# A graph convolution with slice attention: the mean's shift moved to the front of VectorE's round

### Which function is being tuned?

```python
edge_index = jnp.stack([src, dst])                      # 50000 edges, sorted by dst
x = x + gnn(_layernorm(x), W1, b1, W2, b2, edge_index)  # two graph convolutions, 50000 x 256
x = x + ffn(_layernorm(x)[None], ...)[0]

def ffn(x, ...):                                        # 8 heads of 64 channels, 64 slices
    fx_mid = heads(x @ W_fx + b_fx)
    x_mid = heads(x @ W_x + b_x)
    slice_weights = softmax((x_mid @ W_slice + b_slice) / temp, axis=-1)
    slice_token = einsum('bhnc,bhng->bhgc', fx_mid, slice_weights) / (slice_weights.sum(2) + 1e-5)
    # attention among the 64 slices of a head, then back to the rows
    ...
```

### What was edited?

VectorE's instruction for the mean's shift of the tile three ahead now comes ahead of `make_x1`, as the first instruction of its round, or the second where the round begins with the copy of the sources. Before, it came between the statistics (`make_stats`) and the mean (`make_mean`) of the tile four ahead. No instruction is added or removed, and the waits are the same.

```diff
                     farther = shifted_group(m, it, b, RING + 1)
                     if farther is not None:
                         sources(*farther)
+                if later is not None:
+                    make_mean_shift(*later)
                 if far is not None:
                     make_x1(*far)
                 if not last:
@@
                     got_rest(*edges)
                 if far is not None:
                     make_stats(*far)
-                if later is not None:
-                    make_mean_shift(*later)
-                if far is not None:
                     make_mean(*far)
                 make_top(t, par)
```

### What did one profiled run look like?

How to read it: one execution, slowest core, us unless ns; L and a number is a source line. 1 busy time by engine, 2 the same in 40 slices (tenths; PEclk the granted TensorE clock), 3 DMA queues, 4 the chain that set the end, 5 groups by cost and what they waited for, 6 DMA issues and landing times. The chain is left out here.

```text
span 3866.0 us, 101843 instructions
## 1 busy us (share of the span) xinstructions
PE 3719.7 (96%) x21746; PEld 3058.2 (79%) x21747; DVE 3285.1 (85%) x9192; ACT 2238.5 (58%) x7655; POOL 2392.8 (62%) x3170
## 2 busy tenths in 40 slices
PE   5999889999999987999999999999999989999999
PEld 4999878888888875666666666666666679999999
DVE  8999889999999977999999999999999745555555
ACT  1777656666666665666666666666666523333333
POOL 2777678888788856666666666666666423333333
PEclk8999999999999998999999999999999989999999
DMA  2888778888888874444444444444444368888886
GB/s 87 263 262 262 243 229 274 273 276 276 271 274 272 277 236 139 163 163 162 161 152 160 155 163 162 163 157 159 151 161 163 130 219 282 281 278 279 281 279 231
DMA packets 436678, 828.59 MB, mean 214 GB/s; under 512 B 32131, under 2 KB 335491, under 8 KB 411396
## 3 DMA queue, kind: packets, MB, share of 16 engines
q1 hardware_dynamic: 398852, 723.88, 55.4%
q0 software_dynamic: 37632, 102.81, 9.3%
HBM read 465.85 MB, written 360.71 MB: 214 GB/s over the span
## 5 line engine op out<-in xcount | busy, mean ns | idle before, releaser
L1680 PE MATMUL tokens_n<-weights_n,y 128*128 128x512 f32 x1564 | 735.3, 593 | 0.0
L1928 POOL TENSOR_TENSOR o_base<-o_x,b_out 128x256 f32<-128x256 f32 x392 | 276.7, 735 | 473.3 <-DVE o_out L1938 449.2
L1098 PE MATMUL agg_n<-got_n,hot_n 128*128 x2352 | 542.8, 381 | 27.1 <-DMA got_n<-messages,src_now_n 23.3
L1458 POOL TENSOR_TENSOR weights_n<-expd_n,inv_total_n 128x512 f32<-128x512 f32 x392 | 455.3, 1161 | 118.3 <-DVE inv_total_n L1553 118.1
L1919 ACT ACTIVATE o_hi<-o_turned 128x512 fp32r<-128x512 f32 x392 | 234.1, 597 | 502.2 <-PE o_turned L1907 502.2
L1098 PEld LDWEIGHTS agg_n<-got_n,hot_n 128*128 128x128 f32 x2352 | 448.3, 191 | 91.1 <-issue 30.1
L1944 DVE TENSOR_TENSOR o_lo<-o_turned,o_hi 128x512 fp32r<-128x512 f32 x392 | 271.2, 692 | 262.6 <-ACT o_hi L1919 262.6
L1644 PE MATMUL agg_n<-got_hi_n,hot_n 128*128 x1176 | 454.0, 416 | 37.3 <-DVE got_n L1535 37.3
L1419 ACT ACTIVATE expd_n<-logits_n,neg_top_n 128x64 f32<-128x64 f32 x1568 | 463.7, 307 | 0.0
L990 POOL DMA_INDIRECT got_n<-messages,src_now_n x392 | 408.6, 1042 | 85.5 <-issue 56.7
L1441 POOL DMA_INDIRECT got_n<-messages,src_now_n x392 | 399.8, 1020 | 96.0 <-issue 56.9
(11 more groups left out here) (198 smaller groups left out, 10169.7 us busy)
## 6 DMA issues: line engine op xcount, KB each, us to landing
slice_weights<-weights_n SPq DMA_DIRECT2D x98, 1024.0 KB, 4.2
o_weights<-slice_weights SPq DMA_DIRECT2D x98, 1024.0 KB, 5.9
t_rows<-in_x SPq DMA_DIRECT2D x98, 512.0 KB, 4.5
messages<-t_out SPq DMA_DIRECT2D x98, 512.0 KB, 3.2
own_n<-messages SPq DMA_DIRECT2D x98, 512.0 KB, 5.7
base_n<-in_x SPq DMA_DIRECT2D x98, 512.0 KB, 5.0
messages<-out_n SPq DMA_DIRECT2D x98, 512.0 KB, 3.4
z<-base_n SPq DMA_DIRECT2D x98, 512.0 KB, 3.5
```

What stands on the lines that cost most here:

```text
L1098: done = pe.matmul(agg[:, j, :], hot[:, b * SLOTS + j, n, :], got[:, bass.ds(k, 1), :].rearrange("p a d -> p (a d)"), start=n == 0, stop=n ...
L1458: pool.tensor_tensor(heads(weights[:, b, j, :]), heads(expd[:, j % 2, :]), per_head(inv_total[:, j % 2, :]), ALU.mult).then_inc(weights_ok, 1)
L1680: done = pe.matmul(tokens[c][:, :], m.y[0:rows, b % 2, j, c * P:(c + 1) * P], weights[0:rows, b, j, :], start=at == 0, stop=at == last_tile)
```

### How long did it take before?

| | us |
|---|---|
| median of 3 runs (lowest to highest) | 3871.26 (3870.05 to 3872.11) |
| the profiled execution's own time | 3867.97 |
| its span | 3866.0 |
| TensorE busy in the span | 3719.7 (96%) |
| VectorE busy in the span | 3285.1 (85%) |
| ScalarE busy in the span | 2238.5 (58%) |
| GpSimd busy in the span | 2392.8 (62%) |

### Faster or slower?

Change in run time: +5.9%.

The changed kernel takes 4100.11 us (median of 6 runs, 4097.95 to 4100.95) against 3871.94 us for the kernel before in the same session (3870.05 to 3873.3): a ratio of 1.0588, 95% interval 1.0578 to 1.0598. It is 228 us slower. The profiled execution has a span of 4098.2 us.

A forecast was written before the change was run, and what follows sets the result against it. The prediction took TensorE to bound the attention pass narrowly before and VectorE after. 0.84 us over 294 rounds gave 247 us, less some 12 us for existing waits: 3871 + 235 = 4106 us; predicted 4105 us, range 4045 to 4145.

The forecast's parts named there:

- The limit: Attention pass: TensorE sets the pace before, at 4.11 us a tile; VectorE becomes the limit after, at about 4.56 us.
- The slack: VectorE in an ordinary round of the attention pass: 3.72 us beside TensorE's 4.11 us a tile, about 0.4 us to spare.
- The wait: At the round's front the mean's shift waits for GpSimd's scaling of the weights in three rounds of four, 0.84 us net.
- What makes an operation wait: At the round's front: a VectorE operation with two SBUF inputs and a GpSimd operation that reads SBUF exclude each other.
- The size: Attention pass: 0.84 us over 294 of 392 rounds is 247 us, some 12 us of it in existing waits; 235 us added.
- the 12 us taken off: Attention pass: some 12 us of the 247 us go into waits that VectorE has already.
- The other side: Round's front: the small operation gets ahead of GpSimd, y is ready sooner, 17 us saved, 3855 us; faster by over 0.2%: 0.08.

### Why was the prediction right?

The main cause: in three rounds of four the mean's shift now stands where GpSimd is still scaling the softmax weights of a tile, and this VectorE operation, which reads two SBUF tiles, doesn't run beside it. It waits about 0.85 us for 0.14 us of work, VectorE's ordinary round grows from 3.72 to 4.51 us, and the pass grows by 227.7 us.

- The limit. The forecast was that TensorE sets the pace before, narrowly, and VectorE after. VectorE does set it after: TensorE was idle 13.3 of 1300 us before and 103 after.
- The slack. Here a step of the forecast missed, though its time came out. It gave VectorE about 0.4 us of slack, TensorE's 4.11 us for a tile less an ordinary round of 3.72 us. But one round in four takes 4.64 us, as its copy waits, and one in sixteen about 7.0 us: once in each pass of the hardware loop VectorE stands still for up to 3.0 us ahead of the copy (2.86 us before the one at 2334.36), and the profile shows nothing that it waits for. These are the make_x1 at either end of sixteen rounds of the kernel before, and the idle time of the two groups ahead of which VectorE can wait for TensorE, from 1700 to 3000 us:

```profile
2268.76 0.48 DVE L1506 SCALAR_TENSOR_TENSOR x_n<-agg_n,dinv,base_n 128x256 f32<-128x256 f32 x1 [0.35 <-issue]
...
2334.87 0.48 DVE L1506 SCALAR_TENSOR_TENSOR x_n<-agg_n,dinv,base_n 128x256 f32<-128x256 f32 x1 [0.35 <-PE agg_n L1646]
```

```profile
L1559 DVE TENSOR_REDUCE neg_top_n<-logits_n 128x8 f32<-128x512 f32 x316 | 218.4, 691 | 5.7 <-issue 5.4
...
L1506 DVE SCALAR_TENSOR_TENSOR x_n<-agg_n,dinv,base_n 128x256 f32<-128x256 f32 x316 | 150.7, 477 | 6.6 <-issue 5.9 <-PE agg_n L1646 0.7
```

Sixteen rounds take 66.1 us here (65.9 on average in the middle of the pass), 4.1 us for each tile, and VectorE was idle ahead of these two groups for only 12.3 of 1300 us; the rest of its idle time lay ahead of the copy (54.0 us) and between its own statistics and mean (31.2 us). TensorE was held up by VectorE in turn: a tile took it 4.05 us undisturbed (2341.44 to 2345.49), and 5.20 us (2331.98 to 2337.18) when VectorE had stood still and y waited for the mean's shift. So VectorE had almost nothing to give, and the sum was near because it took off 12 us and not that slack: 0.4 us in each of 294 rounds would have taken 118 of its 247 us away. The kernel with the mean's shift behind make_x1 shows the same: its ordinary round takes 4.12 us, which is TensorE's 4.11, and yet it took 3986.66 us, 115 more than the kernel before.

- The wait. The forecast took it from operations that were already waiting in that place: the copy of the source indices, 1.01 us beside GpSimd's scaling and 0.17 us without, and a subtraction of two SBUF tiles. It held: 290 of the 392 mean's shifts last 1.00 us and end 0.01 to 0.03 us after a scaling. An extra product of two SBUF operands in that place, with the mean's shift left where it was, took 788 ns on average and cost 234 us in all (4105.71 against 3871.71 us). An extra reciprocal of one operand took 156 ns and cost 12 us. With GpSimd's scaling cut to an eighth the changed kernel took 3857.4 us.
- What makes an operation wait. It goes with the number of SBUF operands, rather than with the kind of instruction: make_x1 is the same instruction as the mean's shift, but takes one of its tiles from PSUM, and before the change it stood first in that round and took 0.48 us at 2354.36, with the scaling running until 2355.35. All 283 make_x1 of the kernel before that run within a scaling take 0.47 or 0.48 us. This agrees with the Trainium skill, "SBUF — State Buffer", "Who interferes with whom", where a VectorE instruction with two SBUF inputs contends with a GpSimd instruction that reads SBUF, and one with a single SBUF input doesn't, outside the modes that use two ports. The copy here, with one operand, does wait; the same section of the Trainium skill lets copies use such a mode. Which mode the copy ran in, no run here shows.
- The size. The forecast was 0.84 us in 294 rounds, 247 us, less 12 us for waits that VectorE had anyway: 235 us. In the rounds of the timelines, the time from one make_x1 to the next grew by 0.91 us in the round behind the copy (3.66 to 4.57), by 0.79 us in the next two (3.72 to 4.51), and fell by 0.05 us in the last, at whose end the copy waits in both kernels (4.64 to 4.59). That is 2.44 us for four tiles, 0.81 us for each of three, and 239 us for 98 groups; 228 us were measured. The wait was put a little too long. At its old place the mean's shift had cost VectorE nothing: from the statistics to the mean it is 0.57 us in both kernels (2355.55 to 2356.12 before, 2313.29 to 2313.86 after). That the 12 us taken off come near the 11 us between 239 and 228 is luck: the idle time of 12.3 us in 1300 is still 10.9 us after. The 11 us lie at the ends of the pass: sixteen rounds grow by 9.8 us in its middle (65.9 to 75.7), but the first 32 grew by 15.5 us where that rate gives 19.5, and the last 23 by 6.9 where it gives 14.0.
- The other side, that the small operation gets ahead of GpSimd (3855 us), didn't come: in the timeline read here the mean's shift comes up at 2311.31, after the scaling has been started at 2311.08.

### What carries over to other kernels?

Before a VectorE instruction is moved, look at what GpSimd does at its new place: if both read SBUF and VectorE's has two operands there, expect it to pay the rest of GpSimd's operation. Here that was 0.85 us for an operation of 0.14 us. Such a wait isn't listed as one; it hides in the duration (786 ns on average in place of 136, with 0.9 us idle ahead of the mean's shift in 1300 us), so an instruction that has two durations in one trace (here a copy of 0.17 and 1.01 us) tells where the busy places are. Here an operation that took a tile from PSUM (make_x1, 0.48 us) and one with a single operand (a reciprocal, 0.15 us) stood there free of it, though a copy with a single operand did not. And read an engine's slack over a whole pass of the loop, not from an ordinary round: rounds of 3.72 us beside TensorE's 4.11 looked like 0.4 us to spare, and over sixteen rounds there was almost nothing.

### What did the runs show of the hardware that was not expected?

The exclusion goes both ways, and it also shifts GpSimd. The scaling's end keeps to the end of VectorE's operation that makes `hot` from two SBUF tiles: that ends at 2310.84 + 0.55 = 2311.39 in the kernel after, and the scaling, which started at 2311.08, ends 0.90 us later. In another round of the same trace `hot` ends at 2315.91 and the scaling, started at 2315.72, lasts 1.09 us and ends at 2316.81, again 0.90 us later. So it is in all 379 of the 392 scalings of that trace which begin while `hot` runs: they end 0.89 to 0.92 us behind it, though they last from 1.08 to 1.25 us. Two scalings at the end of the pass, at 3306.70 and 3309.81, have no VectorE operation beside them and last 1.04 us, so the wait adds some 0.04 to 0.21 us to a scaling.
